# Delta-rule stage: the first level of the triangular inverse from GpSimd products and a summing matmul

## The edit

The first level joins neighbouring tokens, so of all key products only those of a token with the one before it are needed. GpSimd now forms these products channel by channel, for keys and for wanted queries, in step 0, behind the decay multiplications; a matmul with a constant matrix (-1 for keys, 1 for queries) sums over the channels and leaves the sum in every row, and a predicated copy puts it where it belongs, directly into `tm`. The tile `m0`, its mask product, its transposes and the subtraction from `tm` go. GpSimd's step 1 no longer waits for TensorE. On VectorE the setting of `tm` moves from part B1 to part B0 of step 1, the emptying of the key bank from B0 to B1, and the copies into `t2` from step 2 to B1 of step 1.

```diff
@@ tensor, Bp, part 0, per head b @@
+                        elif s == 1:
+                            pe.wait_ge(*b_pairs.at(i, 2 * b + 2))
+                            pe.wait_ge(*b_got.at(i, b + 1))
+                            if i == 0:
+                                pe.wait_ge(minus_made, 1)
+                            nc.tensor.matmul(bank_k[b][:, 0:T // 2], minus[:], pairs[:, b, 0:T // 2], start=True, stop=True)
+                            nc.tensor.matmul(bank_k[b][:, T // 2:T // 2 + HALF_T // 2], ones, pairs[:, b, T // 2:], start=True, stop=True).then_inc(b_kk.sem, 1)
+                            continue
...
@@ tensor, Bp, part 1 @@
-                        if l == 0:
-                            pe.wait_ge(*c_tt.at(i - 1, b + 1))
-                            for c in range(NC_):
-                                mm = nc.tensor.transpose(bank_t[b][:, c * CH:(c + 1) * CH], chunks(m0, b)[:, c, :], eye)
-                            mm.then_inc(b_zl.sem, 1)
-                            continue
...
@@ vector, Bp @@
+                if s == 1 and k == 0:
+
+                    dve.wait_ge(*c_turned.at(i - 1))
+                    nc.vector.tensor_copy(tm[:], bcast(eye, 1, G)).then_inc(b_init.sem, 1)
                 if k == 0 and s <= LEVELS:
                     for b in range(PB):
+                        if s == 1:
+                            continue
                         dve.wait_ge(*b_kk.at(i, 2 * s + b + 1))
...
-                        part = chunks(mt[l % 2], b).rearrange("p g (n h) -> p g n h", h=1 << l) if l else half_cols(m0, b, 0, 1)
+                        part = chunks(mt[l % 2], b).rearrange("p g (n h) -> p g n h", h=1 << l)
                         nc.vector.tensor_tensor(part, both[:, :, 0], bcast(mask, 1, NC_), ALU.mult).then_inc(b_m.sem, 1)
                         nc.vector.copy_predicated(half_cols(bt[p], b, l, 1, OC), bcast(mask, 1, OC).bitcast(U32), both[:, OC0:, 1]).then_inc(b_got.sem, 1)
                 l = s - 2
                 if s == 1 and k == 1:
 
-                    dve.wait_ge(*c_turned.at(i - 1))
-                    nc.vector.tensor_copy(tm[:], bcast(eye, 1, G)).then_inc(b_init.sem, 1)
-                if k == 2 and l >= 0:
+                    for b in range(PB):
+                        dve.wait_ge(*b_kk.at(i, 2 + b + 1))
+                        if b == 0:
+                            dve.wait_ge(*b_init.at(i))
+                        got = bank_k[b][:, 0:T // 2].rearrange("p (g n) -> p g n", g=NC_)
+                        nc.vector.copy_predicated(half_cols(tm, b, 0, 0)[:, :, :, 0], bcast(level_mask[:, LEVELS, :], 1, NC_).bitcast(U32), got).then_inc(b_tm.sem, 1)
+                        dve.wait_ge(*b_got.at(i, b + 1))
+                        got = bank_k[b][:, T // 2:T // 2 + HALF_T // 2].rearrange("p (g n) -> p g n", g=OC)
+                        nc.vector.copy_predicated(half_cols(bt[p], b, 0, 1, OC)[:, :, :, 0], bcast(level_mask[:, 0, :], 1, OC).bitcast(U32), got).then_inc(b_got.sem, 1)
+                        dve.wait_ge(*b_tm.at(i, b + 1))
+                        nc.vector.tensor_copy(t2[:, b].rearrange("p q (n h) -> p (q n) h", h=2), half_flat(tm, b, 1, 1)).then_inc(b_t2.sem, 1)
+                if k == 2 and l >= 1:
...
-                        if l == 0:
-
-                            if b == 0:
-                                dve.wait_ge(*b_init.at(i))
-                            dve.wait_ge(*b_zl.at(i, b + 1))
-                            got = bank_t[b][:].rearrange("p (n two) -> p n two", two=2)[:, :, 0:1]
...
@@ gpsimd, Bp, part 0, per head b @@
-                        pool.wait_ge(*b_kk.at(i, 2 * s + b + 1))
+                        if s == 1:
+                            pool.wait_ge(*b_pairs.at(i, 2 * b + 2))
+                        else:
+                            pool.wait_ge(*b_kk.at(i, 2 * s + b + 1))
...
                             nc.gpsimd.tensor_tensor(queries, queries, dec[p][0][:, wanted(b)], ALU.mult).then_inc(b_qd.sem, 1)
+                            firsts = ks[p][:, tok(b)].rearrange("p (n two) -> p n two", two=2)[:, :, 0]
+                            seconds, wants = (tile.rearrange("p (n two) -> p n two", two=2)[:, :, 1] for tile in (keys, queries))
+                            pool.wait_ge(*b_kd.at(i, b + 1))
+                            pool.wait_ge(*b_kk.at(i - 1, 2 + b + 1))
+                            nc.gpsimd.tensor_tensor(pairs[:, b, 0:T // 2], seconds, firsts, ALU.mult).then_inc(b_pairs.sem, 1)
+                            pool.wait_ge(*b_qd.at(i, b + 1))
+                            nc.gpsimd.tensor_tensor(pairs[:, b, T // 2:], wants, firsts[:, HALF_T // 2:], ALU.mult).then_inc(b_pairs.sem, 1)
```

More of the change, by code:

```diff
@@ L1287, in delta_stage @@
         beta = sb("beta", [P, PB, T])
-        level_mask = sb("level_mask", [P, LEVELS, HALF])
+        level_mask = sb("level_mask", [P, LEVELS + 1, HALF])
         sides = [sb(f"sides{p}", [P, 3, PT]) for p in range(2)]
@@ L1301, in delta_stage @@
         nega = sb("nega", [P, 2, PB])
-        m0, mt = sb("m0", [P, G, CH]), [sb(f"mt{i}", [P, G, HALF]) for i in range(2)]
+        pairs, mt = sb("pairs", [P, PB, T // 2 + HALF_T // 2]), [sb(f"mt{i}", [P, G, HALF]) for i in range(2)]
+        minus = sb("minus", [P, P])
         tm, tt = sb("tm", [P, G, CH]), sb("tt", [P, G, CH])
@@ L1315, in delta_stage @@
         a_lin, b_kk, b_turned, b_zl, b_tl, c_turned, c_kt, c_rl, c_ul, c_ol, c_sl, c_nl, c_wl = tallies(
-            "pe", a_lin=16, b_kk=2 * (LEVELS + 1), b_turned=2 * (LEVELS - 1), b_zl=2 * LEVELS, b_tl=2 * (LEVELS - 1), c_turned=PB, c_kt=PB, c_rl=PB * (NC_ - 1), c_ul=PB * NC_, c_ol=PB * OC,
+            "pe", a_lin=16, b_kk=2 * (LEVELS + 1), b_turned=2 * (LEVELS - 1), b_zl=2 * (LEVELS - 1), b_tl=2 * (LEVELS - 1), c_turned=PB, c_kt=PB, c_rl=PB * (NC_ - 1), c_ul=PB * NC_, c_ol=PB * OC,
             c_sl=PB * (NC_ - 1), c_nl=PB, c_wl=KC)
@@ L1321, in delta_stage @@
         a_conv, a_less, a_sp, a_nrm, a_nrm_k, b_init, b_m, b_got, b_tm, b_t2, c_r, c_s, c_nrm, c_add = tallies(
-            "dve", a_conv=6 * TAPS, a_less=PB, a_sp=3 * PB, a_nrm=PB, a_nrm_k=PB, b_init=1, b_m=2 * LEVELS, b_got=2 * (LEVELS + 1), b_tm=2 * LEVELS, b_t2=2 * (LEVELS - 1), c_r=PB * (NC_ - 1),
+            "dve", a_conv=6 * TAPS, a_less=PB, a_sp=3 * PB, a_nrm=PB, a_nrm_k=PB, b_init=1, b_m=2 * (LEVELS - 1), b_got=2 * (LEVELS + 1), b_tm=2 * LEVELS, b_t2=2 * (LEVELS - 1), c_r=PB * (NC_ - 1),
             c_s=PB * (NC_ - 1), c_nrm=PB, c_add=KC)
-        a_sq, a_ks, b_kd, b_qd, b_dec, c_gate = tallies(
-            "pool", a_sq=4, a_ks=PB, b_kd=2 * (LEVELS + 1), b_qd=2 * (LEVELS + 1), b_dec=2 * LEVELS, c_gate=PB)
+        a_sq, a_ks, b_kd, b_qd, b_pairs, b_dec, c_gate = tallies(
+            "pool", a_sq=4, a_ks=PB, b_kd=2 * (LEVELS + 1), b_qd=2 * (LEVELS + 1), b_pairs=2 * PB, b_dec=2 * LEVELS, c_gate=PB)
         w_high = [Tally(signals(f"dl_w_high{m}")) for m in range(D_MATS)]
@@ L1333, in delta_stage @@
         beta_in = signals("dl_beta_in")
-        mask_in, cleared = signals("dl_mask_in"), signals("dl_cleared")
+        mask_in, cleared, minus_made = signals("dl_mask_in"), signals("dl_cleared"), signals("dl_minus_made")
         ln = Norm(nc, K, signals, "ln2", X, XN, True, EPS5, (norm[:, 0:KC], norm[:, KC], norm[:, KC + 1], None), bank_k + bank_t + [bank_c[0]], mask_padding=True, parts=parts)
@@ L1338, in delta_stage @@
         zero, eps5, eps6, qscale, one = (K.small[:, n:n + 1] for n in (ZERO, EPS5, EPS6, QSCALE, ONE))
-        CLEAR = (m0, z)
+        CLEAR = (z,)
         beta_rows = gate[0:HEADS].rearrange("p b t -> p (b t)")
@@ L1500, in Bp @@
                         pe.wait_ge(*b_t2.at(i, 2 * (l - 1) + b + 1))
+                        if l == 1:
+                            pe.wait_ge(*c_tt.at(i - 1, b + 1))
                         for q in range(NC_ // 2):
@@ L1503, in Bp @@
                         mm.then_inc(b_turned.sem, 1)
-                if k == 1 and l >= 0:
+                if k == 1 and l >= 1:
                     for b in range(PB):
                         n = 2 * l + b
-                        pe.wait_ge(*b_m.at(i, n + 1))
-                        if l == 0:
-                            pe.wait_ge(*c_tt.at(i - 1, b + 1))
-                            for c in range(NC_):
-                                mm = nc.tensor.transpose(bank_t[b][:, c * CH:(c + 1) * CH], chunks(m0, b)[:, c, :], eye)
-                            mm.then_inc(b_zl.sem, 1)
-                            continue
+                        pe.wait_ge(*b_m.at(i, n - 1))
                         pe.wait_ge(*b_ts.at(i, n - 1))
@@ L1749, in Bp @@
                         n = 2 * (l - 1) + b
-                        act.wait_ge(*b_zl.at(i, 2 * l + b + 1))
+                        act.wait_ge(*b_zl.at(i, 2 * (l - 1) + b + 1))
                         if l > 1:
@@ L1821, in _ @@
                 nc.vector.memset(buf[:], 0.0).then_inc(cleared, 1)
+            nc.vector.memset(minus[:], -1.0).then_inc(minus_made, 1)
```

(16 more changed lines are left out.)

## What the kernel has to compute

```python
def step(S, inp):
    q_t, k_t, v_t, ge_t, b_t = inp
    S = S * ge_t[..., None]                      # decay per channel
    kv = jnp.einsum('bhk,bhkv->bhv', k_t, S)
    upd = (v_t - kv) * b_t[..., None]
    S = S + jnp.einsum('bhk,bhv->bhkv', k_t, upd)
    o_t = jnp.einsum('bhk,bhkv->bhv', q_t, S) * scale
    return (S, o_t)
```

## Baseline

| what | value |
|---|---|
| median of 3 runs (lowest, highest) | 912.52 us (912.11, 914.32) |
| profiled execution, its span | 912.18 us, 910.1 us |
| busy share of the span: PE, DVE, ACT, POOL | 92%, 67%, 62%, 55% |
| delta stage, 437 to 824 us (seven turns): PE busy | 366.2 of 387 us, granted clock 1.00 |
| one turn, 548 to 603 us: busy PE, DVE, ACT, POOL | 52.7, 44.8, 41.3, 41.7 of 55 us |
| PE, line 1612: one matmul of 128x256 f32 (two records) | 0.60 us |
| POOL, line 2058: product of 128x128 f32, mean | 0.49 us |
| DVE, line 1926: `tm` set to the unit matrices, 128x1024 | 0.87 us |
| DVE, line 1921: predicated copy of 128x128, mean | 0.33 us |
| DVE, line 1944: copy of 128x256 into `t2`, mean | 0.40 us |

### One profiled run, no edit

How to read it: one execution, slowest core, us unless ns; L and a number is a source line. 1 busy time by engine, 2 the same in 40 slices (tenths; PEclk the granted TensorE clock), 3 DMA queues, 4 the chain that set the end, 5 groups by cost and what they waited for, 6 DMA issues and landing times. The chain is left out here.

```text
span 910.0 us, 15853 instructions; the slowest of 8 cores (907.3 to 910.1 us)
## 1 busy us (share of the span) xinstructions
PE 841.4 (92%) x4908; PEld 683.1 (75%) x4908; DVE 609.5 (67%) x1295; ACT 568.2 (62%) x1278; POOL 501.1 (55%) x642
## 2 busy tenths in 40 slices
PE   7978999999979999967999999999999999999997
PEld 4436777777757888735788888888888888888776
DVE  4544555555545988667798787888878878766431
ACT  3955555555436666567676867768677686873542
POOL 0113444555414865224878687786877778677400
PEclk9979999999999999996999999999999999999999
DMA  7010454111022222061101001010020101000000
GB/s 231 1 48 29 158 193 154 47 48 46 1 84 61 79 60 58 11 187 52 54 21 56 2 25 65 24 65 1 24 66 24 66 1 36 2 13 1 2 0 12
DMA packets 20417, 48.02 MB, mean 53 GB/s; under 512 B 4688, under 2 KB 8272, under 8 KB 19440
## 3 DMA queue, kind: packets, MB, share of 16 engines
q1 hardware_dynamic: 20336, 47.02, 16.2%
HBM read 46.68 MB, written 0.33 MB: 52 GB/s over the span
## 5 line engine op out<-in xcount | busy, mean ns | idle before, releaser
L2057 POOL TENSOR_TENSOR dl_sides<-dl_sides,dl_dec 128x512 f32<-128x512 f32 x112 | 140.6, 1256 | 67.3 <-PE dl_k L1494 67.3
L1494 PE MATMUL dl_k<-dl_sides 128*128 128x128 f32 (+1 forms) x896 | 111.3, 277 | 2.2 <-POOL dl_sides L2057 1.3
L1494 PEld LDWEIGHTS dl_k<-dl_sides 128*128 128x128 f32 x896 | 107.7, 193 | 4.5 <-POOL dl_sides L2057 1.4
L1461 PE MATMUL dl_a<-XN_part,dl_w_part 128*128 128x512 f32 (+2 forms) x384 | 84.0, 357 | 8.5 <-DVE dl_yq L1862 5.1
L763 POOL TENSOR_TENSOR att_prob<-att_prob,att_inv 128x128 f32<-128x128 f32 (+1 forms) x64 | 45.5, 719 | 69.2 <-DVE att_inv L794 69.2
L1461 PEld LDWEIGHTS dl_a<-XN_part,dl_w_part 128*128 128x128 f32 x384 | 59.6, 193 | 19.8 <-DVE dl_yq L1862 7.1
L1759 ACT ACTIVATE dl_z<-dl_t 64x128 f32<-64x128 f32 x192 | 51.9, 271 | 32.2 <-PE dl_t L1520 28.5
L1941 DVE TENSOR_TENSOR dl_tm<-dl_tm,dl_t 128x256 f32<-128x256 f32 x112 | 46.6, 416 | 36.0 <-PE dl_t L1529 35.0
L1122 POOL TENSOR_TENSOR moe_up_part<-moe_up,moe_up_part 128x512 fp32r<-128x512 f32 x25 | 36.2, 1448 | 52.6 <-ACT moe_up_part L1063 52.6
L1520 PEld LDWEIGHTS dl_t<-dl_tm,dl_mt 128*128 128x128 f32 x384 | 47.9, 190 | 15.3 <-issue 11.2
L788 DVE CUSTOM_DVE_ANT_0 att_s<-att_s,causal 128x128 f32<-128x128 f32 (+1 forms) x64 | 31.9, 498 | 38.3 <-PE att_s L569 37.2
(11 more groups left out here) (328 smaller groups left out, 2260.3 us busy)
## 6 DMA issues: line engine op xcount, KB each, us to landing
dw_proj<-in_delta_w SPq DMA_DIRECT2D x8, 1152.0 KB, 6.1
att_w<-in_attn_w SPq DMA_DIRECT2D x16, 512.0 KB, 4.5
moe_up<-in_ff_up SPq DMA_DIRECT2D x5, 1024.0 KB, 7.1
dl_beta<-beta_rows SPq DMA_DIRECT2D x16, 256.0 KB, 3.6
moe_down<-in_ff_down SPq DMA_DIRECT2D x5, 512.0 KB, 7.9
dw_out<-in_delta_w SPq DMA_DIRECT2D x8, 256.0 KB, 5.6
moe_share<-route_rows SPq DMA_DIRECT2D x8, 256.0 KB, 3.3
moe_up<-in_ff_up SPq DMA_DIRECT2D x1, 1280.0 KB, 8.6
```

The lines of the kernel that those rows point to most:

```text
L1461: mm = nc.tensor.matmul(out[:, 0:width], w_parts[w][:, b, (KC * m + c) * P:(KC * m + c + 1) * P], rhs(x, c), start=n == 0, stop=n == len(p ...
L1494: mm = nc.tensor.matmul(bank_k[b][:, c * CH:c * CH + reads * HALF], ks[p][:, at], second, start=True, stop=True)
L2057: nc.gpsimd.tensor_tensor(both, both, bcast(d.rearrange("p n two -> p two n"), 3, half), ALU.mult).then_inc(b_kd.sem, 1)
```

## Measured

The edit cost 3.2% of the run time.

| | before | after |
|---|---|---|
| median | 912.7 us | 943.0 us |
| ratio, 95% interval | | 1.0318 (1.0297 to 1.0338) |
| profiled execution's own time, its span | 912.18, 910.1 us | 940.35, 938.4 us |
| one turn with TensorE at full clock | 56.2 us | 58.6 us |
| one turn, part of it at a lower clock | none | 59.2 to 60.3 us |

The change made the kernel 3.2% slower, some 30 us. In some executions of any kernel one die ran slower; the comparisons leave these out, and where that matters the time given is the ratio times 912.5 us.

The account below looks back on a forecast made before the run. TensorE was taken to set the pace. Two new waits delay the state matmul 2.8 us; less 1.03 us of transposes, 1.8 us per turn, about 14 us over eight turns, less 3 us: 923 us, range 908 to 931.

Parts of the forecast that it names:

- Direction: Whole kernel: slower by over 0.3%, chance 0.72; within 0.3% had 0.09, faster by over 0.3% had 0.19.
- The saved work: TensorE's first-level matmuls and transposes: four new matmuls take some 1.3 us, so 1.7 us less per turn.
- the case in which the kernel gets faster: TensorE never meets the new waits, whole 1.7 us per turn gained, about 899 us; faster by over 0.3%: chance 0.19.
- The first wait: TensorE before the second head's matmul: GpSimd's products add about 2.5 us; linear matmul and ScalarE's take slip 1.3 us.
- The second wait: TensorE's next key matmuls wait while VectorE empties the key bank behind the convolution; state matmul starts 2.8 us later.
- The net of both waits: TensorE's turn: 2.8 us later less the transposes' 1.03 us, 1.8 us slower per turn, about 14 us over eight.
- I take off 3 us: Whole kernel: mask product and subtraction taken off VectorE give a little back, some later waits shrink; 3 us less.
- a wait that is put in front of it is lost time: TensorE, busy 52.7 of 55 us and running in order: any wait put before it counts as lost time.

## Afterwards

### Why the prediction was wrong in size

**The main cause.** TensorE paces this stage and runs in order, and in step 1 of the inverse it now stands still twice in each turn: 1.94 us until GpSimd has formed the second head's products, and 1.77 us until VectorE has emptied the key bank. Its own work fell by 1.0 us a turn, its idle time rose by 3.4 us, and a turn at full clock went from 56.2 to 58.6 us. Besides, TensorE's clock fell to half behind these waits in 27 of the 48 middle turns (six on each of the eight cores). The slowest core took 28.3 us more in the profiled execution: some 16 us are the longer turns, counted at full clock over the first seven, some 8 us are the low clock in them, and 4.3 us lie in the last part, from the start of the eighth turn on, where TensorE waited 4.2 us for products and the clock was low for some 10 us; the stage began 0.8 us earlier.

What came back when one thing was changed: with the emptying of the bank put back ahead of the convolution, and nothing else changed, the kernel took 933.4 us instead of 943.0; with GpSimd's products left out from the second pair of heads on it still took 939.0 us; with both waits moved and every product in place 931.6 us, and 924.4 us when `tm` was set in step 0 as well. So most of the loss comes from where the new work stands in the engines' orders, not from its amount. How the 30 us divide between GpSimd and VectorE is not shown: in a turn at full clock leaving the products out gave 1.2 us and the earlier emptying 0.6 us, the other way round than in the kernel's time. Without the products the wait for the bank grew to 2.60 us, and the clock was low in 46 of 48 middle turns.

**Direction: right.** The forecast was slower, at 923 us and with a range to 931; it came to 943.0 us. The two waits that it named are the two in the trace.

**The saved work: mis-sized.** It said that four new matmuls take 1.3 us, so that TensorE saves 1.7 us a turn. They took 0.59, 0.38, 0.70 and 0.38 us, and its busy time at full clock fell by 1.0 us. The 923 us do not rest on this, only the case in which the kernel gets faster.

**The first wait: right, somewhat small.** It said that the products add 2.5 us and delay the end of the first-level matmuls by 1.3 us. They took 0.83 + 0.51 us for the second head, 2.7 us a turn for both, and the delay was 1.7 us. Both inputs of such a product are read at every second element; a dense product of 256 elements had taken 0.75 us, this one 0.83.

**The second wait: right, somewhat small.** It said that VectorE empties the bank with five copies of 0.3 to 0.45 us and that the state matmul comes 2.8 us later. The predicated copies took 0.72 and 0.49 us, but their records overlap, and the five took 2.05 us together, as forecast. The state matmul came 3.4 us later, mainly because the excess of the first wait was handed on. The net of both waits, 1.8 us a turn in the forecast, was 2.4 us.

**A step that failed: "I take off 3 us".** It expected later waits to shrink and the work taken off VectorE to help. Nothing came back: VectorE was busy 46.7 us a turn instead of 46.3, and the turn grew by as much as its first part did, 3.4 us less 1.0 us.

**The larger step that failed: a wait was counted as its length alone.** That "a wait that is put in front of it is lost time" was all that the sum had for it, and what TensorE's clock does behind a wait was put at nothing. Behind these waits the granted clock fell to 0.50 (1.2 GHz) for about 3.4 us (6.8 us in one turn) in 27 of the 48 middle turns, and six matmuls of 1.64 us took 2.68. That made 59.2 to 60.3 us of a 58.6 us turn, some 8 us over the first seven turns of the slowest core. In the last turn, where no projections stand between, TensorE waited 1.85 and 2.37 us, the clock was at 0.50 for some 10 us, and the last part of the kernel took 4.3 us more than before. The Trainium skill, page "TensorE: Matmul & The Clock Gate", section "What's actually happening", has two states, 1.2 and 2.4 GHz. The trace agrees: the granted clock is 0.50 in a stretch inside such a fall and 1.00 around it.

The clock's share was not isolated by a run. With the first wait filled by matmuls whose results are overwritten the kernel took 943.9 us: the clock still fell in 20 of 48 middle turns, now always behind the second wait, and five turns came in with a copy into `tm` of 5.8 us. Nor does a fall always cost: with the emptying put back it came in 44 of 48 middle turns, and a turn took 58.0 us with it and 57.9 without.

**What was not seen: VectorE behind GpSimd.** The change puts the copy that sets `tm` (1024 elements) beside an unbroken run of GpSimd's instructions. It took 1.56 us instead of 0.86 in the usual turn, and 5.73 us in one turn of one core, which was 5.8 us longer. With GpSimd's products merely added to the kernel before, the usual turn grew by 0.5 us only, but the kernel took 949.5 us: every core had one to three middle turns of 63 us and more, in which that copy took 5.9 us, and in the first turn of seven cores it took 7.1 us. The Trainium skill, page "SBUF — State Buffer", section "Who interferes with whom", has a rule for this: a VectorE copy in a two-port mode and GpSimd take a shared pair of ports by turns, whoever issues first for its whole instruction, and a VectorE instruction with two inputs in SBUF contends with a GpSimd instruction that reads SBUF. The trace agrees in that VectorE stood behind GpSimd, with a copy (5.88 us) and with a product of two SBUF inputs (6.4 us and more). It goes further than one instruction: eight instructions of GpSimd started and ended before the copy did.

**Open.** In which turns the copy comes to stand behind the whole run of GpSimd, and in which it slips in between two instructions in 0.71 us, was not found. Nor was it separated whether the kernel with `tm` set in step 0 has no such turn because of the place or of the instruction; the instruction alone, in the old place, did not help (967 us against 949.5). A kernel without the products and with `tm` in step 0 was not run, so what is left to each engine is open too.

### What to carry to other kernels

Work taken off the pacing engine is worth nothing if what replaces it arrives later at the same place in that engine's order: follow each new producer to the instruction that waits for it, in time from the start of the turn, before counting the matmuls saved. When an instruction that empties a buffer moves behind a long one on its engine, the next writer of that buffer waits for both; here the order of two pieces of VectorE's program was worth 9.6 us, and leaving out the products that the change was about only 4.0 us. Where VectorE and GpSimd both work in SBUF, look for the one large copy that stands beside a GpSimd without pauses, and for short waits of TensorE that are followed by a lower clock.

### What was not expected of the hardware

- A VectorE copy of 1024 elements, 0.71 us where it slipped in, took 5.9 to 7.1 us in other turns beside GpSimd: it let not one but some eight GpSimd instructions pass and ended 0.55 us after the last of them. A product of two SBUF inputs in its place did the same (1.24 us or 6.4 to 7.7 us).
- Waits of 1.8 to 2.6 us of TensorE, in a stage where it is busy nine tenths of the time, were followed by 3 to 4 us at half clock in some turns and not in others of the same kernel; in the last turn two waits, of 1.85 and 2.37 us, came with 10 us at half clock on the slowest core, and in the kernel with `tm` set in step 0 waits of 2.4 and 1.8 us came with more than 16 us.
- Predicated copies from PSUM of 256 and 128 elements that write every second element took 0.72 and 0.49 us; in the same trace those of 128 elements into whole blocks took 0.28 to 0.44 us.
